# Another order of the steps in a turn on all four engines, a pair spread over five turns instead of four

### What does this kernel compute?

```python
# block 0: gated cross attention to the context
mp = ctx @ W_mem.T
c = softmax(x @ mp.T / sqrt(256)) @ mp
gate = sigmoid([x, c] @ W_gate.T + b_gate)
x = rmsnorm(x + gate * c) * norm_w
# block 1: two experts, chosen per token by vm
h = rmsnorm(x) * ln_in_w
q, k, v = where(vm, h @ v_qkv, h @ l_qkv)      # 16 heads of 16, rotary on q and k
h1 = x + where(vm, a @ v_dense, a @ l_dense)   # a = causal self attention
h2 = h1 + cross_attention(rmsnorm(h1), ctx)    # 16 heads of 8
m = rmsnorm(h2)
out = h2 + where(vm, mlp_v(m), mlp_l(m))       # silu(gate) * up, then down; inner width 688
```

### Which lines change?

The `body` of each of the four compute engines has another order, and a pair is spread over five turns (offsets 0 to 4) instead of four. Steps of the end of a pair move to offset 4 on TensorE, and the bodies of ScalarE, VectorE and GpSimd are cut at another place of the cycle, so their offsets shift too. Waits are added where the old order alone kept a buffer from being overwritten. The bias product of the gate becomes a step of its own, and the first six turns are unrolled on every engine.

```diff
 FF = 688
 FT = -(-FF // P)
 FC = FF // 2
-STAGES = 4
+FIRST = 6
 TILES = PAIRS + 1
 EPS = 1e-6
 MASKED = -1e30
...
             if not (isinstance(v, int) and v <= 0):
                 eng.wait_ge(s, v)
-        def turns(eng, body, first=STAGES, stages=STAGES):
+        def turns(eng, body, stages, first=FIRST):
...
                 do(fetch, 0)
                 do(store, 4)
-            turns(sp, body, stages=STAGES + 1)
+            turns(sp, body, 5)
             for p in range(2):
                 sp.wait_ge(h2_stored[p], 16 * (PAIRS // 2))
...
                 gp.tensor_copy(scal[p][:, 2:4], mask_tab[:, bass.ds(2 * j, 2)]).then_inc(scal_done, 1)
             def rstd_h1(j, p):
+                for h in range(2):
+                    after(pool, p2_done[h], j - 1)
                 root(ss2, rstd2[p], v2, ss2_done, v2_done, rstd2_done, j + 1)
             def rotate2(j, p):
...
             def body(do):
                 do(rstd_fused, 1)
                 do(rstd_x1, 1)
+                do(rstd_h1, 3)
+                do(slot_of, 3)
+                do(rotate2, 1)
                 do(expand_cross, 2)
-                do(slot_of, 2)
-                do(rotate2, 1)
-                do(rstd_h1, 2)
+                do(expand_self, 1)
                 do(fuse, 0)
-                do(expand_self, 1)
-            turns(pool, body)
+            turns(pool, body, 4)
             for p in range(2):
...
             def x_high(j, p):
                 act.wait_ge(xcT_loaded[p], 8 * (j - p) + 16)
+                after(act, mz_ready, j)
                 sc.activation(xhi[:, :], xcT[p][:, 0:D], ACT.Copy).then_inc(xhi_done, 1)
             def exp0(j, p):
                 act.wait_ge(nmax0_done, j + 1)
+                after(act, p0n_done, j)
                 for b in range(2):
                     r = slice(64 * b, 64 * b + 64)
                     last = sc.activation(p0[r, r], B[0][r, 0:SEQ], ACT.Exp, bias=nmax0[r, :], accum_out=sum0[r, :])
                 last.then_inc(p0_done, 1)
             def context_high(j, p):
+                after(act, mz_ready, j)
                 copy(achi[:, :], B[0][:, SEQ + P:SEQ + 2 * P], acT_ready, j + 1, achi_done)
             def tanh(j, p):
                 act.wait_ge(mz_ready, j + 1)
+                after(act, gmc_done, j)
                 sc.activation(th[:, :], B[2][:, D:2 * D], ACT.Tanh, scale=0.5).then_inc(th_done, 1)
             def square_fused(j, p):
+                after(act, v0_done, j)
                 square(fused, fused_done, j + 1, junk, ss0, ss0_done)
             def square_x1(j, p):
+                after(act, v1_done, j)
                 square(x1[p], x1_done, j + 1, junk, ss1, ss1_done)
             def x1_high(j, p):
+                after(act, qkv_ready[2], j)
                 copy(x1hi[:, :], B[0][:, 0:D], x1T_ready, j + 1, x1hi_done)
             def l_of(c, bank):
                 def step(j, p):
                     act.wait_ge(scal_done, 2 * j + 2)
+                    after(act, (q_evac, k_evac, v_evac)[c], j)
                     act.wait_ge(qkv_ready[c], j + 1)
                     sc.activation(l_part[:, c * D:(c + 1) * D], B[bank][:, D:2 * D], ACT.Copy, scale=scal[p][:, 1:2]).then_inc(lpart_done[c], 1)
                 return step
...
             l_of_q, l_of_k, l_of_v = l_of(0, 1), l_of(1, 2), l_of(2, 1)
             def copy_kT(j, p):
+                after(act, kexp_done, j)
                 copy(kT[:, :], B[5][:, D:2 * D], qkT_ready, j + 1, kT_copied)
             def copy_qT(j, p):
+                for h in range(2):
+                    after(act, s_sc[h], j)
                 copy(qself[:, :], B[5][:, 0:D], qkT_ready, j + 1, qT_copied)
             def copy_ckT(j, p):
...
                 act.wait_ge(ckv_ready, j + 1)
+                after(act, pv2_ready, 2 * (j - 1))
                 for b in range(2):
                     for r in range(2):
                         last = sc.activation(heads(vbd2[p][b][:, :], CHD + 1)[64 * r:64 * r + 64, :, r, 0:CHD],
...
                 sc.activation(mlp_hi[:, bass.ds(j * MLP_PART, MLP_PART)], mlp_raw[p][:, :], ACT.Copy).then_inc(rawhi_done, 1)
             def body(do):
+                do(exp0, 1)
+                do(split_qkv(0), 1)
+                do(copy_p2T(1), 4)
+                do(att_high, 3)
+                do(context_high, 1)
+                do(copy_kT, 2)
+                do(copy_ckT, 2)
+                do(catt_high, 4)
+                do(tanh, 1)
+                do(split_qkv(1), 1)
+                do(copy_qT, 2)
                 do(copy_cv, 2)
                 do(square_fused, 1)
-                do(copy_ckT, 2)
+                do(x_high, 0)
+                do(l_of_v, 2)
+                do(copy_h1T, 3)
+                do(mlp_high, 0)
+                do(square_h1, 3)
+                do(copy_cqT, 3)
+                do(x1_high, 1)
+                do(square_x1, 1)
+                do(exp_self(0), 2)
+                do(l_of_q, 1)
+                do(exp_self(1), 2)
                 do(exp_cross(0), 3)
-                do(mlp_high, 0)
-                do(l_of_v, 2)
+                do(copy_pT(0), 2)
+                do(l_of_k, 1)
+                do(copy_pT(1), 2)
+                do(split_dense, 1)
+                do(copy_p2T(0), 3)
                 do(exp_cross(1), 3)
-                do(copy_p2T(0), 3)
-                do(x1_high, 1)
-                do(exp_self(0), 2)
-                do(x_high, 0)
-                do(copy_p2T(1), 3)
-                do(exp_self(1), 2)
-                do(copy_pT(0), 2)
-                do(square_x1, 1)
-                do(split_dense, 1)
-                do(copy_pT(1), 2)
-                do(exp0, 0)
-                do(split_qkv(0), 0)
-                do(split_qkv(1), 0)
-                do(catt_high, 3)
-                do(l_of_k, 1)
-                do(att_high, 2)
-                do(l_of_q, 1)
-                do(context_high, 0)
-                do(copy_h1T, 2)
-                do(square_h1, 2)
-                do(copy_cqT, 2)
-                do(tanh, 0)
-                do(copy_kT, 1)
-                do(copy_qT, 1)
-            turns(act, body)
+            turns(act, body, 5)
             def square_row(s, p):
...
             def max0(j, p):
                 dve.wait_ge(s0_ready, j + 1)
+                after(dve, p0_done, j)
                 ve.tensor_reduce(nmax0[:, :], B[0][:, 0:SEQ], AX.X, ALU.max, negate=True).then_inc(nmax0_done, 1)
             def norm0(j, p):
                 dve.wait_ge(p0_done, j + 1)
                 ve.reciprocal(rs0[:, :], sum0[:, :]).then_inc(rs0_done, 1)
                 dve.wait_ge(rs0_done, j + 1)
+                after(dve, p0T_ready, j)
                 ve.tensor_scalar(p0n[:, :], p0[:, :], rs0[:, 0:1], None, ALU.mult).then_inc(p0n_done, 1)
             def copy_p0T(j, p):
                 dve.wait_ge(p0T_ready, j + 1)
+                after(dve, acT_ready, j)
                 ve.tensor_copy(p0T[:, :], B[0][:, SEQ:SEQ + P]).then_inc(p0T_copied, 1)
             def context_low(j, p):
...
             def rotate(j, p):
                 dve.wait_ge(rot1_done, j + 1)
                 dve.wait_ge(rot2_done, 2 * j + 2)
+                after(dve, qkT_ready, j)
                 ve.tensor_tensor(qkr[:, :], rot1[:, :], rot2[:, :], ALU.add).then_inc(qkr_done, 1)
             def shift_self(h):
...
                 ve.tensor_tensor(mlp_lo[:, part], mlp_raw[p][:, :], mlp_hi[:, part].bitcast(F32), ALU.subtract).then_inc(rawlo_done, 1)
             def body(do):
+                do(x_low, 0)
+                do(norm_x1, 1)
+                do(add_vv, 2)
+                do(x1_low, 1)
+                do(shift_self(0), 2)
+                do(shift_self(1), 2)
+                do(shift_cross(0), 3)
                 do(shift_cross(1), 3)
-                do(norm_x1, 1)
-                do(shift_self(0), 2)
-                do(x1_low, 1)
-                do(split_dense, 1)
-                do(shift_self(1), 2)
-                do(add_vv, 2)
-                do(divide_cross, 3)
+                do(add_vq, 1)
                 do(scale_xW, 0)
+                do(add_vk, 1)
                 do(max0, 0)
                 do(read_tables, 0)
-                do(x_low, 0)
+                do(rotate1, 1)
                 do(divide_self, 2)
+                do(norm0, 0)
+                do(rotate, 1)
+                do(copy_p0T, 0)
+                do(att_low, 2)
+                do(divide_cross, 3)
+                do(context_low, 0)
+                do(split_qkv(0), 0)
+                do(mlp_low, 1)
                 do(catt_low, 3)
-                do(norm0, 0)
-                do(att_low, 2)
-                do(add_vk, 1)
-                do(copy_p0T, 0)
-                do(add_vq, 1)
-                do(rotate1, 1)
+                do(gate_context, 0)
+                do(read_counts, 0)
+                do(split_qkv(1), 0)
+                do(split_dense, 1)
                 do(add_dense, 2)
-                do(split_qkv(0), 0)
```

(79 more changed lines are left out.)

### What did one profiled run look like?

One profiled execution on the slowest core, in us unless ns is written; L12 is line 12 of the kernel. 1 busy time (PEld: TensorE's weight loads), 2 busy tenths in 40 slices (PEclk: granted clock), 3 DMA queues, 4 the chain that ended last, 5 costly groups with the idle time before them and its releaser, 6 DMA issues.

```text
span 942.7 us, 22959 instructions
## 1 busy us (share of the span) xinstructions
PE 854.0 (91%) x7263; PEld 700.1 (74%) x7264; DVE 625.7 (66%) x1427; ACT 490.2 (52%) x1428; POOL 496.3 (53%) x1040
## 2 busy tenths in 40 slices
PE   4699999999999999999999999999859999999994
PEld 3467777677776677777677776677539999999994
DVE  4577777777777777777777777777524545455452
ACT  3356556666556666556666556665423434343441
POOL 2345555545555545555545555545434666666662
PEclk9989999999999999999999999999959999999998
DMA  6001111010011100011000011000000111111110
GB/s 208 24 24 29 31 33 51 28 28 28 28 37 47 28 28 28 28 36 49 28 28 28 28 39 45 28 28 7 12 23 24 35 39 39 39 39 39 39 39 17
DMA packets 29497, 33.86 MB, mean 36 GB/s; under 512 B 5440, under 2 KB 26882, under 8 KB 29474
## 3 DMA queue, kind: packets, MB, share of 16 engines
q1 hardware_dynamic: 25250, 25.01, 8.9%
q0 software_dynamic: 4224, 8.56, 2.9%
HBM read 25.14 MB, written 8.55 MB: 36 GB/s over the span
## 4 chain that ended last, share of the span: by engine, by line
PE 69%; DVE 12%; issue 7%; ACT 4%; POOL 4%; DMA 2%; SPq 1%; POOLq 0%; ACTq 0%; DVEq 0%
PE bank L1073 42%; PE bank L1080 9%; DVE vbd L912 4%; PE bank L1219 4%; PE bank L1203 4%; POOL kself L448 3%; PE bank L1267 2%; DVE mx L841 2%; ACT probs2T L559 2%; DVE bank L843 2%; PE bank L1200 1%; DVE x1lo L893 1%; PE bank L1140 1%; PE bank L1057 1%; PE bank L1116 1%
## 5 line engine op out<-in xcount | busy, mean ns | idle before, releaser
L393 POOL TENSOR_TENSOR v<-ss,eps 128x1 f32<-128x1 f32 x129 | 24.2, 187 | 257.3 <-ACT junk L564 251.0
L841 DVE TENSOR_REDUCE mx<-bank 128x8 f32<-128x512 f32 x128 | 87.8, 686 | 28.4 <-PE bank L1267 20.9
L843 DVE TENSOR_TENSOR bank<-bank,mx 128x512 f32<-128x512 f32 x128 | 89.5, 699 | 4.4
L1080 PE MATMUL bank<-cst,probs 128*128 128x128 f32 x512 | 82.1, 285 | 8.1 <-ACT probs L628 5.7
L1073 PE MATMUL bank<-mlp_hi,dense_hi 128*128 x264 | 87.7, 335 | 1.3 <-DVE dense_lo L1017 1.1
L1073 PE MATMUL bank<-qkv_hi,x1hi 128*128 128x512 f32 x192 | 86.0, 448 | 0.0
L1073 PE MATMUL bank<-mlp_lo,dense_hi 128*128 x264 | 84.4, 322 | 0.0
L387 POOL TENSOR_TENSOR tick<-nhalf 1x1 f32<-1x1 f32 x261 | 48.0, 184 | 64.4 <-DVE probs L1023 42.1
L395 POOL TENSOR_TENSOR rstd<-v,nhalf 128x1 f32<-128x1 f32 x129 | 72.2, 560 | 10.1
L1080 PEld LDWEIGHTS bank<-cst,probs 128*128 128x128 f32 x512 | 58.0, 143 | 25.5 <-issue 11.9
L1073 PE MATMUL bank<-qkv_lo,x1hi 128*128 128x512 f32 x192 | 76.7, 400 | 0.0
(11 more groups left out here) (219 smaller groups left out, 2502.4 us busy)
## 6 DMA issues: line engine op xcount, KB each, us to landing
xcT<-in_xcT SPq DMA_DIRECT2D x32, 192.0 KB, 2.4
mlp_raw<-in_mlp_w SPq DMA_DIRECT2D x32, 134.0 KB, 2.4
xin<-in_x SPq DMA_DIRECT2D x32, 128.0 KB, 2.1
h_rows<-h SPq DMA_DIRECT2D x32, 128.0 KB, 2.1
cin<-in_ctx SPq DMA_DIRECT2D x32, 64.0 KB, 2.5
mlp_lo<-in_qkv_w SPq DMA_DIRECT2D x2, 768.0 KB, 8.3
mlp_lo<-in_l_w SPq DMA_DIRECT2D x1, 640.0 KB, 4.9
kself<-h_rows,gi POOLq DMA_INDIRECT x33, 2.9
```

The lines of the kernel that those rows point to most:

```text
L841: ve.tensor_reduce(ms, s3, AX.X, ALU.max).then_inc(m_done[h], 1)
L843: ve.tensor_tensor(s3, s3, ms.unsqueeze(2).to_broadcast([P, HH, SEQ]), ALU.subtract).then_inc(done[h], 1)
L1080: last = te.transpose(dst[:, t * P:(t + 1) * P], src[:, t * P:(t + 1) * P], ident)
```

### How fast was the old version?

| | |
|---|---|
| time, median of 3 | 945.2 us |
| profiled execution, time | 944.46 us |
| profiled execution, span | 942.7 us |
| PE (TensorE matmul) busy | 854.0 us, 91% |
| PEld (TensorE weight load) busy | 700.1 us, 74% |
| DVE (VectorE) busy | 625.7 us, 66% |
| ACT (ScalarE) busy | 490.2 us, 52% |
| POOL (GpSimd) busy | 496.3 us, 53% |
| chain that ended last | PE 69%, DVE 12%, issue 7%, ACT 4%, POOL 4%, DMA 2% |

### What was expected?

The prediction took the attention phase to be bound by TensorE and the order in which it meets the other engines: 945.2 - 45 (shorter turns) + 5 (fill and drain) = 905 us, range 888 to 930.

### What happened to the run time?

New time over old: 1.0206, so slower.

The changed kernel takes 964.38 us (median of 4 runs, 962.0 to 966.55) against 945.08 us before, a ratio of 1.0206 [1.0182, 1.0231]: slower by 19.3 us. 905 us was forecast, with a range of 888 to 930.

What follows compares the result with a forecast made beforehand.

Steps and rivals of the forecast that it cites:

- TensorE and the order of meeting set the turn: Attention phase, 32 turns: bound by TensorE with the order in which it meets other engines; TensorE busy 282.13 of 300 us.
- the 4.65 us of a turn in which the old one's chain ran off TensorE: Old attention turn of 20.04 us: 4.17 us through ScalarE and VectorE, plus 0.48 us issue before the self scores.
- 18.55 was forecast: Attention turn in the new order: about 18.55 us, 1.5 us less, over some 30 full turns, 45 us saved.
- a floor of 18.0 us: Attention turn's estimated minimum: 15.39 us of TensorE chain plus some 2.6 us TensorE still does during the 4.17 us.
- the prediction's own prices: TensorE work in the 4.17 us: two weighings about 0.6 us each, one product 0.49, two flips of four 0.44 each.
- every product stands one to five us of other TensorE work behind the steps it depends on: New attention order: for instance, probabilities flipped after q and k projections, v projected well before it is weighed.
- the added waits cost nothing: Attention turns: added waits are on events long past, priced at nothing beyond what lies between 18.0 and 18.55 us.
- Fill and drain, 5 us forecast: Start and end of the attention phase: one turn more, adding 4 to 5 us; drain before about 46 us.
- The rival named for "slower": Strict VectorE order holds up TensorE: turns of 20.2 us, longer drain, 955 us; slower had chance 0.09.
- load of 15.4 us: VectorE's work in one attention turn, in strict order, with four shifts ahead of add_vq and scale_xW.

### Why was the prediction wrong?

**The main cause of the slowdown.** The new order puts VectorE's scaling of the probabilities of block 0 (p0n, 128x128) 0.18 us behind the start of GpSimd's 1.9 us expansion of the cross keys, and p0n ends only when that expansion has ended: it takes 1.80 us instead of 0.29 us. TensorE needs p0n next, for a transpose (the flip of p0n), and idles for it in every turn (1.25 us on average over 300 to 600 us), and after such gaps its granted clock fell to 0.50 in eight of 27 turns. With one wait that lets GpSimd start only after p0n, and all else of the change kept, the kernel took 908.1 us instead of 964.4.

- **That TensorE and the order of meeting set the turn, and that the new order would hide the 4.65 us of a turn in which the old one's chain ran off TensorE: right.** With the collision away, TensorE was busy 300 of 300 us, and a turn took 18.65 us, where 18.55 was forecast and 20.19 was measured before. The difference of 1.5 us came out because both ends of it were 0.1 us low. The old turn was read from one turn of 20.04 us, but turns alternate between 20.0 and 20.4. The new one stood on a floor of 18.0 us, and that was a misreading: TensorE did three flips of four probability tiles while the old chain was off it, not two, which makes the floor 18.4 at the prediction's own prices. They are these (kernel before: start us, us, what):

```profile
430.72 0.60 PE L1080 MATMUL bank<-cst,probs 128*128 128x128 f32 x4
432.69 0.60 PE L1080 MATMUL bank<-cst,probs 128*128 128x128 f32 x4
434.05 0.66 PE L1080 MATMUL bank<-cst,probs 128*128 128x128 f32 x4 [0.18 <-ACT probs L628]
```

- **That in the new order every product stands one to five us of other TensorE work behind the steps it depends on: this is the step that failed.** For the flip of p0n it doesn't hold. With the collision away TensorE took p0n up 0.24 us after it was done (414.54 and 414.78 us in the turn shown for that kernel), against 1.04 us in the old order, so any delay of p0n beyond that reaches TensorE. And there was a delay, because the forecast moved steps about with their lengths of before, and priced only data and order between them. p0n's length isn't its own: 0.29 us alone, 0.61 us before, 1.80 us after, by how much of GpSimd's instruction was left when it began (0.53 us before, 1.72 after). This could be seen in the kernel before: p0n has a median of 0.61 us and a minimum of 0.285, and ends within 0.08 us of GpSimd's end. It costs 20.03 - 18.65 = 1.38 us a turn (the turn with the clock kept up, against the turn without the collision), 37 us in 27 turns.
- **TensorE's clock: not foreseen.** With TensorE waiting for p0n in each turn, eight of 27 turns took 21.6 to 21.8 us instead of 20.0, because the granted clock fell from 1.00 to 0.50 for three to four microseconds after the gap. With the gap filled by transposes and the slow p0n kept, the kernel took 949.3 us, 15.1 less. In the 27 turns from the first to the 28th store the split is plain: 553.7 us with the gap, 540.9 with the gap filled, 503.6 with p0n short, so 12.7 us are the clock's and 37.3 the wait's. Outside these turns no run separates the two. The Trainium skill, "TensorE: Matmul & The Clock Gate", section "What's actually happening", says that the clock's default state is the throttled one and that activity releases it. The filled gap agrees: over 300 to 600 us the granted clock was 0.98 with the gap idle and 1.00 with it filled.
- **That the added waits cost nothing: right for the turns.** They are all in the kernel of 908.1 us, whose turns are filled by TensorE.
- **Fill and drain, 5 us forecast: half of it, and for another reason in the drain.** The fill grew by 5.2 us and the drain by 4.7, 10.0 in all; in the kernel of 908.1 us by 4.3 and 3.4. The longer drains come with a lower granted clock: 0.80 in both kernels, against 0.92 in the kernel before. In the kernel with the gap filled, which has the new order too, the drain had 0.92 and took 67.4 us, as before (67.7). So the drain did not grow for the additional turn in that trace. Why its clock differs is open.
- **The rival named for "slower" was VectorE holding up TensorE, at 955 us.** The engine and the size were near the mark, by luck, as the reason was not: neither its strict order nor its load of 15.4 us held TensorE up (both are in the kernel of 908.1 us), but one instruction stretched by GpSimd. Its chance of 0.09 was too low, since the longer instruction was visible.

The mechanism has a second witness. With p0n moved to ScalarE, it ran beside the same GpSimd instruction in 0.40 us, and VectorE's next instruction (qkr, a sum of two 128x512 tiles) took the collision: 2.38 us instead of 0.68, 940.1 us in all. The Trainium skill, "SBUF — State Buffer", section "Who interferes with whom", gives the rule: VectorE and GpSimd share a port pair as an exclusive lock; when a `tensor_scalar` in a two-port mode meets a GpSimd instruction, or a VectorE instruction with two SBUF inputs meets a GpSimd one that reads SBUF, the one that comes second blocks until the first has finished. The traces agree on who waits: p0n ends 0.07 us after GpSimd, qkr 0.56 us after it (416.58 and 416.02), and in the kernel of 908.1 us, where VectorE's qkr came 0.10 us earlier, GpSimd's expansion is the one that takes 2.35 instead of 1.90 us. They don't show that all of the second one is held up: each ends sooner after the first than it takes alone: p0n 0.07 us after it and 0.29 us alone, qkr 0.56 and 0.68, the expansion 1.76 and 1.90. Which port p0n and qkr use isn't shown by any trace; that they end only after GpSimd's expansion is.

The order before had the collision too. There p0n was 0.32 us longer than alone and its flip came 1.04 us after it: with the same wait added, that kernel took 945.0 us against 944.6, no difference. So the collision's price, nothing before and 56 us after, came from two things that the new order did at once: it moved p0n from the end of GpSimd's expansion to its start, and it put the product that needs p0n right behind it. No run does one without the other.

### What carries over to other kernels?

When steps are reordered between engines, a step's measured length is not a constant: compare its median with its minimum, and look for a GpSimd instruction that ends with it. Then treat VectorE instructions that read and write only SBUF and long GpSimd instructions as one resource, place them apart, and let the one off the critical path wait; here one semaphore wait turned 964.4 us into 908.1. Moving a single victim to another engine isn't enough when the next VectorE instruction slides into the same place. VectorE instructions that read a PSUM bank were not stretched: this one ran wholly within the expansion of 414.61 to 416.96 us in the kernel of 908.1 us, and took what it takes elsewhere.

```profile
415.40 0.42 DVE L957 TENSOR_TENSOR attlo<-bank,atthi 128x256 fp32r<-128x256 f32 x1
```

It also pays to ask, for each product of the new order, how much other work of TensorE stands between the step that makes its input and the product itself. Here that was 0.24 us for the flip of p0n.

### What did the runs show of the hardware that was not expected?

- Idle gaps of TensorE of 1.1 to 1.4 us, once per 20 us turn, were followed by the lower granted clock (0.50, 1.2 GHz) in eight of 27 turns, each some 1.6 us longer. The kernel before, in which no matmul waited longer than 0.9 us between 88 and 630 us, kept 1.00 from 300 to 600 us. About 1.1 us of transposes in the gap kept it at 1.00. With p0n on ScalarE, where TensorE waited 0.9 us in every turn, the clock fell once in 27 turns, though the kernel before had waits as long. No run shows where the limit lies. This is the row of that fall (the third number from its end is the granted clock):

```profile
181.00:184.00 3.00, 3.00 (x10) 2.52 (x10) 1.16 (x4) 1.60 (x7) 1.89 (x1) 0.50 0.32 100
```

- Who loses is decided by who starts first: VectorE's qkr is 2.38 us when GpSimd began 0.07 us earlier, and GpSimd's expansion is 2.35 us when VectorE began 0.10 us earlier.
- A milder collision of the same kind stands in the new order: VectorE's half of the rotation (rot) began 0.36 us behind GpSimd's half (404.38 and 404.02 us) and took 0.94 us on average over 100 to 600 us, against 0.69 before (the rows below give the busy time in us and the mean in ns, first before, then after). It costs nothing once p0n is short: in the kernel of 908.1 us rot takes as long (0.93 us on average), and TensorE is busy 300 of 300 us.

```profile
L920 DVE TENSOR_TENSOR rot<-qk,trig 128x512 f32<-128x512 f32 x24 | 16.6, 692 | 0.8
L937 DVE TENSOR_TENSOR rot<-qk,trig 128x512 f32<-128x512 f32 x24 | 22.6, 941 | 0.0
```
